# A one-layer ViT block on one core: the tail of the second layer norm issued in another order

## The diff under test

Four instruction lists are reordered; one filler matmul goes before the transposes of tile 2, the three between tiles 3 and 4 go, and of the three after tile 4 two stay. The arithmetic is the same.

```diff
 # GpSimd
             rms_scale(1)
             ln2_scale(0)
             ln2_moves(0)
+            rms_scale(2)
             ln2_scale(1)
             ln2_moves(1)
-            rms_scale(2)
             rms_scale(3)
+            ln2_scale(2)
             rms_scale(4)
-            ln2_scale(2)
             ln2_moves(2)
             ln2_scale(3)
             ln2_moves(3)
+            ln2_scale(4)
             pool.wait_ge(mxh_done, TT - 1)
             nc.gpsimd.tensor_tensor(mx1..., mxh..., mv2..., ALU.subtract)
             pool.wait_ge(mx1_step, 1)
             nc.gpsimd.tensor_tensor(mx1..., mx1..., rstd2..., ALU.mult)
-            ln2_scale(4)
 # ScalarE
             rms_square(3)
+            ln2_apply(1)
             rms_square(4)
-            ln2_apply(1)
             ln2_apply(2)
             xh_out(0)
-            xh_out(1)
-            xh_out(2)
-            ln2_apply(3)
             n = tok(TT - 1)
             act.wait_ge(ln2_mv, TT)
             nc.scalar.activation(mean_diag...)
+            ln2_apply(3)
+            xh_out(1)
+            xh_out(2)
             xh_out(3)
             xh_out(4)
 # VectorE
             gated(3)
+            ln2_max(0)
             mask_scores(5)
             gated(4)
             ln2_stats(1)
-            ln2_max(0)
+            ln2_max(1)
             gated(5)
             residual(2)
             ln2_stats(2)
-            ln2_max(1)
             residual(3)
             ln2_stats(3)
-            ln2_max(2, 3)
+            ln2_max(2)
             residual(4)
             ln2_stats(4)
-            ln2_max(4)
+            ln2_max(3, 4)
 # TensorE
-            keep_warm(WARM_BANK, 2)
+            keep_warm(WARM_BANK, 1)
             transpose_ln2(2)
             keep_warm(WARM_BANK, 3)
+            spread_max(0)
             transpose_ln2(3)
-            keep_warm(WARM_BANK, 3)
-            spread_max(0)
             transpose_ln2(4)
-            keep_warm(WARM_BANK, 3)
+            keep_warm(WARM_BANK, 2)
```

## What the kernel has to compute

```python
def _srmsnorm(y):
    ms = jnp.mean(jnp.square(y), axis=-1, keepdims=True)
    return y * jax.lax.rsqrt(ms + EPS)
...
    out = u * _srmsnorm(out)
    out = out @ out_w.T + out_b
...
def quant_act_uint8(x):
    s = jax.lax.stop_gradient(jnp.maximum(jnp.max(x), EPS)) / 255.0
    q = jnp.clip(jnp.round(x / s), 0.0, 255.0) * s
...
h = h + attention(_layernorm(h))
h = h + ffn(_layernorm(h))      # quant_linear, relu, quant_linear
```

## The kernel as it stood

| | |
|---|---|
| median of 3 executions | 72.76 us (72.67 to 73.12) |
| the profiled execution | 72.14 us, its span 70.3 us |
| busy in the span | TensorE 64.4 us, VectorE 53.0, ScalarE 39.6, GpSimd 31.9 |
| granted TensorE clock | full speed in all 40 slices |
| chain that ended last, by engine | TensorE 75%, ScalarE 11%, VectorE 6%, GpSimd 3%, issue 2% |

### Profiler output for the unedited kernel

The page is one execution under the profiler, slowest core; times in us unless marked ns, Lnnn a source line. Parts: engine busy times, 40 slices in busy tenths (PEclk is TensorE's granted clock), DMA queues, the critical chain, the costliest instruction groups (busy, mean ns, idle before and its releaser), DMA issues.

```text
span 70.3 us, 1522 instructions
## 1 busy us (share of the span) xinstructions
PE 64.4 (92%) x538; PEld 50.0 (71%) x538; DVE 53.0 (75%) x128; ACT 39.6 (56%) x78; POOL 31.9 (45%) x81
## 2 busy tenths in 40 slices
PE   2999999999999999999999999999779799999930
PEld 1368888787898999989888797878545453577710
DVE  0065085679799999969979299858997899979960
ACT  3369912849477126610126766964493389999400
POOL 6100599152951069302980696075756880232000
PEclk9999999999999999999999999999999999999999
DMA  0899999999600079929890002989000000000054
GB/s 3 247 414 390 408 356 324 424 414 444 289 0 0 9 156 272 248 54 203 219 242 10 0 0 53 176 157 213 6 0 0 0 9 0 0 0 0 0 181 164
DMA packets 8935, 10.70 MB, mean 152 GB/s; under 512 B 4704, under 2 KB 7520, under 8 KB 8672
## 3 DMA queue, kind: packets, MB, share of 16 engines
q1 hardware_dynamic: 8784, 10.57, 49.7%
q10 hardware_dynamic: 144, 0.04, 0.3%
HBM read 6.53 MB, written 0.61 MB: 101 GB/s over the span
## 4 chain that ended last, share of the span: by engine, by line
PE 75%; ACT 11%; DVE 6%; POOL 3%; issue 2%; DVEq 0%; ACTq 0%; POOLq 0%
PE ps L992 21%; PE ps L999 20%; ACT rotT L667 8%; PE ps L1049 7%; PE ps L1084 6%; PE ps L984 5%; PE ps L1065 4%; PE ps L1256 4%; PE ps L1075 3%; DVE y L963 3%; PE ps L1009 2%; ACT xn L611 2%; PE ps L1094 1%; PE ps L1107 1%; DVE fr L919 1%
## 5 line engine op out<-in xcount | busy, mean ns | idle before, releaser
L385 POOL TENSOR_TENSOR rstd<-veps,minus_half 128x1 f32<-128x1 f32 (+1 forms) x10 | 5.9, 590 | 7.7 <-DVE veps L704 4.1
L999 PE MATMUL ps<-fr,xraw 128*128 128x256 f32 (+1 forms) x36 | 8.4, 379 | 0.0
L984 PE MATMUL ps<-filler 128*128 128x512 bf16 x20 | 6.6, 454 | 1.3 <-POOL filler L368 1.3
L999 PEld LDWEIGHTS ps<-fr,xraw 128*128 128x128 f32 (+1 forms) x36 | 6.2, 177 | 1.1
L667 ACT ACTIVATE rotT<-ps,deq_relu 128x592 f32<-128x592 f32 x8 | 6.0, 856 | 1.5 <-DVE hmx L932 1.5
L576 ACT ACTIVATE u<-ps,small 128x296 f32<-128x296 f32 x4 | 2.0, 508 | 7.5 <-PE ps L992 7.5
L999 PE MATMUL ps<-fr 128*128 128x256 f32 x24 | 6.2, 421 | 0.0
L799 DVE TENSOR_TENSOR em<-ps,mask 111x888 f32<-111x888 f32 (+1 forms) x6 | 5.8, 976 | 0.5 <-PE ps L1049 0.5
L999 PEld LDWEIGHTS ps<-fr 128*128 128x128 f32 x24 | 5.1, 216 | 1.5 <-DMA fr<-front 0.8
L1084 PE MATMUL ps<-wo,y 128*128 128x256 f32 (+1 forms) x20 | 6.1, 409 | 0.0
L696 DVE SCALAR_TENSOR_TENSOR h<-small,ps 128x256 f32<-128x256 f32 (+1 forms) x5 | 2.4, 480 | 4.7 <-PE ps L999 4.7
(11 more groups left out here) (129 smaller groups left out, 153.6 us busy)
## 6 DMA issues: line engine op xcount, KB each, us to landing
rotT<-rot SPq DMA_DIRECT2D x8, 296.0 KB, 4.1
wq<-w_qkvu SPq DMA_DIRECT2D x2, 512.0 KB, 8.3
w1s<-w SPq DMA_DIRECT2D x1, 1024.0 KB, 10.7
w2s<-w SPq DMA_DIRECT2D x1, 1024.0 KB, 12.8
fr<-front SPq DMA_DIRECT2D x1, 768.0 KB, 5.5
xraw<-patches SPq DMA_DIRECT2D x2, 384.0 KB, 6.2
out<-y SPq DMA_DIRECT2D x4, 148.0 KB, 1.8
fr<-front SPq DMA_DIRECT2D x1, 512.0 KB, 4.1
```

Of the source, the lines that this page charges most:

```text
L385: return nc.gpsimd.tensor_tensor(dst, src, minus_half[0:n, 0:dst.shape[1]], ALU.pow)
L984: nc.tensor.matmul(ps[:, bank, :], filler[:, 0:P], filler[:, :], start=True, stop=True)
L999: last = nc.tensor.matmul(ps[0:n, acc_bank("tok", i), 0:D], x_k(i, k), wtok_k(k), start=k == 0, stop=k == KF - 1)
```

## Forecast, written ahead of the run

The way to the common maximum at the second layer norm's tail was taken to set the end; 0.65 + 0.7 - 0.36 + 0.1 gave about 1.0 us earlier at the first product, hence 71.75 us, range 71.3 to 72.4.

## On the chip

Change in run time: -1.4%.

The changed kernel takes 71.75 us (median of 20 executions, 71.32 to 72.70) against 72.82 us before (20 executions, 72.23 to 73.50). The ratio is 0.9856, 95% interval 0.9828 to 0.9884: 1.4% faster, about 1.05 us.

The account below looks back on a forecast made before the run.

Parts of the forecast that it names:

- the joined reduction: GpSimd's reduction of the row maxima to one common maximum, behind tile 4's scale: near 52.2 us instead of 53.08, 0.9 us earlier.
- the third: Third term of the sum, -0.36 us: one maximum returns behind the last residual on VectorE.
- the fourth: Last term of the sum, +0.1 us, with fillers before the spreading gone and VectorE's apply of tile 4 limiting there.
- The idle ahead of the residual of tile 2: VectorE, second layer norm: GpSimd's root of tile 2 put first removes a wait; VectorE gains 0.65 us.
- The maxima moved from ahead of the last residual: VectorE: maxima of tiles 1 and 3 move, taking 0.7 us from ahead of the last residual, starting near 49.8 us.
- One maximum comes back behind it (0.36 us): VectorE behind the last residual: one maximum added, 0.36 us, so VectorE reaches the diagonal about 1.0 us earlier.
- The fillers ahead of the spreading: TensorE: three filler matmuls had kept the result until 53.88 us; without them VectorE's apply limits, giving back 0.1 to 0.2 us.
- The unchanged block behind: Feed-forward block after the first product: unchanged, so the gain of about 1.0 us reaches the end whole.
- the way to slower: Transposes and evictions of tiles 3 and 4 follow a no-earlier maximum serially: some 0.4 us, 73.2 us; chance of >1% slower 0.05.

## Afterwards

### Why the prediction was right, and where it was not

All places here are counted from the start of TensorE's mix of attention group 3, which stands ahead of everything that was moved. The main cause, shown: GpSimd made the reciprocal root that the residual of tile 2 needs 0.94 us earlier, so the serial work of VectorE (residual, statistics, maxima) from there to the quantisation scale lost an idle of 0.65 us. With that root alone put back in the changed kernel, the idle was there again and the first feed-forward product came 0.74 us later, out of the 0.99 us that the whole change brings there. It works only together with the rest: the same line moved alone in the kernel before left the time as it was (ratio 1.0006, interval 0.9963 to 1.0048).

- **The size.** The prediction said 71.75 us, from about 1.0 us less at the first product, all of it reaching the end. Measured were 71.75 us and, in the traces, 0.99 us at the first product and 0.89 us at the quantisation of the hidden tensor. That the figures meet is in part luck. The prediction's terms, 0.65 + 0.7 - 0.36 + 0.1, add up to 1.09; the terms measured are 0.72 (the residual of tile 2), 0.62 (the maxima moved from ahead of the last residual), -0.57 (what came behind it) and 0.23 (from the joined reduction to the scale). The loss in the third was 0.21 us larger than forecast and the gain in the fourth 0.13 us larger, so their errors cancel for the most part.
- **The idle ahead of the residual of tile 2, 0.65 us.** Right, and slightly small: that residual is 0.72 us earlier.
- **The maxima moved from ahead of the last residual, 0.7 us, with one of 0.36 us back behind it.** The first half is right: the last residual starts 1.34 us earlier, 0.72 of it from the root, and the diagonal, on which VectorE lays tile 4's maxima for TensorE to spread, 1.01 us earlier, as forecast. The step that failed is "One maximum comes back behind it (0.36 us)", taken as the cost between the last residual and the joined reduction. That stretch grew by 0.57 us, from 1.98 to 2.55 us, and GpSimd set it: its join of the maxima stands behind its scale of tile 4 (0.55 us), which hangs on the last residual's statistics alone, and VectorE waited 0.16 us for it. The prediction had named this order and put the joined reduction 0.9 us earlier; it came 0.77 us earlier. With VectorE's list put back, the last residual was 0.61 us later, the diagonal only 0.28 us and the joined reduction 0.57 us. So moving the maxima is worth 0.57 us and not 0.34 us.
- **The fillers ahead of the spreading.** The prediction said that the three fillers had kept the result until 53.88 us. This failed for the kernel before: with TensorE's new list alone put into it, the scale came 0.01 us earlier and the time did not fall (ratio 1.004, 0.9992 to 1.0088). In the kernel before, the diagonal was ready at about the moment when the last filler was done, so neither alone held the end. That VectorE's own work would limit ahead of the scale once the fillers were gone is right: the scale there starts directly behind it, with no wait for TensorE. The sum gave TensorE's list only 0.1 us, and as the last thing moved it is worth more: with TensorE's list of before in the changed kernel, VectorE waited 0.46 us for the spreading, the first product came 0.44 us later, and the ratio rose to 0.9957 (0.9921 to 0.9992).
- **ScalarE.** The prediction gave its order no term. Put back, it cost 0.12 us in the trace, since the diagonal of the means then came late; where the root alone was moved, the same wait was 0.58 us.
- **The unchanged block behind, and the way to slower.** The prediction had the gain reach the end whole, and put the way to slower as the transposes and evictions of tiles 3 and 4 serial behind the spreading, some 0.4 us if the maximum came no earlier than before. That mechanism is there in the changed kernel itself, at 0.10 us: ScalarE starts its part of the quantisation of the first product's input 0.28 us behind VectorE's, behind the evictions of tiles 3 and 4 (before, both started together), and the second half of the first product comes 0.10 us later. This is read from the traces; no run moves the evictions alone. With a maximum no earlier than before (TensorE's new list alone on the kernel before, and the root put back in the changed one) the serial transposes did not delay the first product either: it started 1.31 and 1.30 us behind the scale, as in the kernel before (1.30). What the prediction's sentence did not have is the clock. With TensorE's new list alone, TensorE stood idle for 0.83 us ahead of the transposes of tile 2 and for 1.24 us ahead of the spreading, then the granted clock was 0.50 (the 1.2 GHz level) from 55 to 58 us, and executions took up to 75.20 us.

What each part is worth at the first product when it alone is taken back from the changed kernel is thus 0.74 (root), 0.57 (maxima), 0.44 (TensorE; 0.34 at the quantisation of the hidden tensor, as its old list also saves the 0.10 us) and 0.12 us (ScalarE), 1.87 us together, while the whole is 0.99 us. The four overlap: after each, another wait ends last. The gain of 0.23 us from the joined reduction to the scale (0.57 us instead of 0.80) is the diagonal's: it is ready before the joined reduction starts, so the matmul that spreads it no longer stands between the reduction and the spreading. With ScalarE's list put back the diagonal came later, and the stretch was 0.73 us again. TensorE's list gave none of it on the kernel before, but it is needed for it: with that list of before in the changed kernel the stretch was 1.02 us.

The prediction took each engine's order as fixed, so that one wait holds all that stands behind it. The Trainium skill, "TensorE: Matmul & The Clock Gate", section "Architectural detail: the array is 16× 32×32, not 1× 128×128", calls ScalarE's and VectorE's queues strictly first in, first out. The trace of the kernel in which the root of tile 2 alone was moved agrees: VectorE waited 0.58 us for one small diagonal from ScalarE, and the joined reduction behind it began at 53.41 us, though GpSimd had its input done at 52.12 us.

### What to carry to other kernels

Where four engines pass a tail to each other, price a reorder by walking the whole chain with all four lists at once: removing the longest idle alone brought nothing, because two other waits of 0.5 us stood right behind it. Look for tiny operations that stand behind others in a list (0.55 us for one root of 128x1 on GpSimd) and put first the one on which the serial engine waits. Follow what was pushed back, too: evictions that moved behind the spreading took 0.10 us back in a block that nobody had touched. Take fillers off the way only together with what shortens the wait they filled, and read the granted clock of many executions, not of one.

### What the runs showed of the hardware

The clock was the surprise. The changed kernel leaves TensorE idle for 0.22 us ahead of the transposes of tile 2 and for 0.84 us ahead of the spreading, and in 20 of 20 executions its mean granted clock was 0.995 or more. With the root put back the two gaps were 0.96 and 0.85 us, and 3 of 4 executions showed 0.971 to 0.975. With TensorE's new list alone on the kernel before they were 0.83 and 1.24 us, and 7 of 12 showed 0.953 to 0.976; none of the 29 executions of the kernel before, taken on the same chip in between, fell below 0.995. With TensorE's list of before in the changed kernel, whose longest such gap was 0.45 us, none of 10 fell below 0.994. With ScalarE's list put back (0.22 and 0.99 us) it was 1 of 4, at 0.976; with VectorE's list put back (0.22 and 1.12 us), none of 6. So the lower clock went along with gaps of about a microsecond, but not each time and not by the longer gap alone. The gaps are those of one profiled execution of each kernel, and no run changed a gap and nothing else, so that they are the cause is not shown. Nor does every long execution have a lower clock: with the root of tile 2 alone moved, one execution took 75.02 us at a mean granted clock of 1.0. The Trainium skill, "TensorE: Matmul & The Clock Gate", section "Part 1: The HAM clock gate (the "warmup" mystery)", says that the gate knows just two states, 1.2 and 2.4 GHz. The stretches agree: whole microseconds stood at 0.50 and the ones around them at 1.00, with 0.89 and 0.90 where the level changed.

The start of the mix of group 3, ahead of which no kernel differs in its instructions, lay between 42.88 and 43.69 us in the eight profiles. That spread of 0.81 us is nearly the size of the effect, so a comparison of two spans alone would have shown 0.4 us where the medians show 1.05.
